# A bf16 product that nobody reads, ahead of each chunk's product in the passes over the edges

## What was changed

In passes whose rows are narrower than 512 (six of the seven), TensorE runs one more product ahead of each chunk's waits. Its weights are 25 columns of the bf16 matrix eTK, its moving data all 416 columns of it, and its result goes to PSUM bank 7 and is read by nobody. The chunks' products take turns over seven banks instead of eight, in the pass of 512 too. The constant MAGIC only moves up in the file.

```diff
     def pass_pe(e, m):
+
+        idle, before = banks.take(m.g, "idle", lo=7, hi=8)
+        if before:
+            e.wait_ge(*of(*before))
         for k in range(KC):
-            ps, before = banks.take(m.g, "added", k)
+            if m.width < 512:
+                e.matmul(idle[0:T, 0:KC], eTK[:, 0:T], eTK, start=True, stop=True)
+            ps, before = banks.take(m.g, "added", k, hi=7)
             if before:
                 e.wait_ge(*of(*before))
             e.wait_ge(*of(m.g, "onehot", k))
...
             e.matmul(ps[0:P, 0:m.full], m.S[k % SRING], m.G[k % RING], start=True, stop=True).then_inc(
                 *put("pass_p", m.g, "summed", k))
+        banks.held[7] = None
```

More of the change, by code:

```diff
@@ L168, in program @@
     zeros = at(41000, D)
+    MAGIC = 12582912.0
     def consts_pool(e):
@@ L1376, in program @@
     ROWS = KC // 4
-    MAGIC = 12582912.0
     HUGE = 3221225472.0
```

## What the kernel has to compute

```python
# layer 1, twice
msg = ew[:, None] * h[src]
agg = jax.ops.segment_sum(msg, dst, num_segments=x.shape[0])
...
# layer 3, three times (rows of 256, 512, 256)
msg = h[src] * norm[:, None]
agg = jnp.zeros_like(h).at[dst].add(msg)
```

## The kernel as it stood

| what | value |
|---|---|
| time, median of 3 | 9619.99 us (9616.29 to 9626.53) |
| the profiled execution's own time | 9617.47 us |
| its span | 9615.6 us |
| mean granted TensorE clock | 0.71 |
| PE busy / PEld busy | 6714.8 us (70%) / 3803.9 us (40%) |
| DVE busy / POOL busy / ACT busy | 4581.6 us (48%) / 3770.5 us (39%) / 1012.5 us (11%) |

### Profiler output for the unedited kernel

The page is one execution under the profiler, slowest core; times in us unless marked ns, Lnnn a source line. Parts: engine busy times, 40 slices in busy tenths (PEclk is TensorE's granted clock), DMA queues, the critical chain, the costliest instruction groups (busy, mean ns, idle before and its releaser), DMA issues. The chain is left out here.

```text
span 9615.6 us, 75343 instructions
## 1 busy us (share of the span) xinstructions
PE 6714.8 (70%) x22881; PEld 3803.9 (40%) x22881; DVE 4581.6 (48%) x10901; ACT 1012.5 (11%) x2360; POOL 3770.5 (39%) x3741
## 2 busy tenths in 40 slices
PE   2795677746667767757577957666677877776695
PEld 1574442324543333336443433245333322433474
DVE  8317446671144444451236476677343477344211
ACT  0111101111110010011122011111000000000121
POOL 0488006633326636622300046500465366564203
PEclk9998655557875665558785566678656999655798
DMA  0121223323513323315301123300232466232344
GB/s 22 36 63 14 70 79 88 94 52 115 143 54 92 92 60 93 93 39 154 90 6 62 72 54 95 88 16 6 87 92 72 127 186 169 84 93 65 124 164 129
DMA packets 338735, 800.84 MB, mean 83 GB/s; under 512 B 113569, under 2 KB 183296, under 8 KB 324174
## 3 DMA queue, kind: packets, MB, share of 16 engines
q0 software_dynamic: 225792, 504.16, 20.0%
q1 hardware_dynamic: 112551, 291.87, 9.0%
HBM read 710.65 MB, written 84.14 MB: 83 GB/s over the span
## 5 line engine op out<-in xcount | busy, mean ns | idle before, releaser
L1790 PE MATMUL bank<-arena 128*125 128x256 f32 (+3 forms) x5824 | 3182.5, 657 | 1118.3 <-DMA arena<-TAB,arena 241.4
L1775 POOL DMA_INDIRECT arena<-TAB,arena x2080 | 1969.2, 947 | 1937.4 <-DMA TAB<-arena 952.1
L1790 PEld LDWEIGHTS bank<-arena 128*125 128x125 f32 x5824 | 1308.5, 277 | 2990.9 <-issue 921.9
L1828 DVE TENSOR_TENSOR arena<-bank,arena 125x256 f32 (+3 forms) x2912 | 1357.9, 466 | 1867.7 <-PE bank L1790 1161.7
L1775 POOL DMA_INDIRECT arena<-TABa,arena x832 | 801.6, 963 | 1751.7 <-SPq L138 1348.9
L1432 POOL DMA_INDIRECT REC<-arena x400 | 510.1, 1275 | 447.3 <-DVE arena L1630 326.0
L1808 DVE TENSOR_SCALAR arena<-arena 128x125 f32<-128x125 f32 x2080 | 651.1, 314 | 50.4 <-DMA TAB<-arena 50.3
L292 PE MATMUL bank<-arena 128*125 128x256 f32 (+2 forms) x1600 | 427.8, 425 | 160.8 <-issue 40.1
L1099 PE MATMUL bank<-arena 128*128 128x250 f32 x2048 | 461.0, 380 | 107.8 <-DVE arena L1230 64.3
L1974 PE MATMUL bank<-arena 125*128 125x100 bf16 (+1 forms) x2496 | 462.2, 322 | 55.1 <-DVE arena L2024 55.0
L1237 DVE COPY arena<-bank 125x512 f32<-125x512 f32 x96 | 66.4, 692 | 899.2 <-PE bank L1113 899.2
(11 more groups left out here) (445 smaller groups left out, 6740.5 us busy)
## 6 DMA issues: line engine op xcount, KB each, us to landing
arena<-L_ffn_pack SPq DMA_DIRECT2D x32, 2054.0 KB, 8.9
arena<-L_ffn_pack SPq DMA_DIRECT2D x64, 1026.0 KB, 6.7
arena<-TAB,arena POOLq DMA_INDIRECT x2080
arena<-SLR SPq DMA_DIRECT2D x52, 500.0 KB
arena<-DLR SPq DMA_DIRECT2D x52, 500.0 KB
arena<-XS SPq DMA_DIRECT2D x96, 250.0 KB
YS<-arena POOLq DMA_DIRECT2D x96, 250.0 KB, 9.9
arena<-TABa,arena POOLq DMA_INDIRECT x832
```

Of the source, the lines that this page charges most:

```text
L1775: e.indirect_dma_start(out=m.G[k % RING][:, 0:m.width], out_offset=None, in_=m.table[:, :], in_offset=bass.IndirectOffsetOnAxis(ap=eidx[:, ...
L1790: e.matmul(ps[0:P, 0:m.full], m.S[k % SRING], m.G[k % RING], start=True, stop=True).then_inc(*put("pass_p", m.g, "summed", k))
L1828: e.tensor_tensor(o, banks.of(m.g, "added", k)[0:P, 0:m.full], o, ALU.add).then_inc(*put("pass_v", m.g, "added", k))
```

## Forecast, written ahead of the run

GpSimd's gather rate, 1.25 us a chunk, plus stalls was taken to bound the passes. Earlier slots saved 78 us, shorter waits and a warm start about 20, delayed products cost about 20: 80 us less, 9540 us, range 9430 to 9650.

## On the chip

The edit cost 4.4% of the run time.

The kernel became slower: 10046.64 us (10043.06 to 10055.1) against 9621.63 us before, a ratio of 1.0444 with a 95% interval of 1.0432 to 1.0455.

What follows compares the result with a forecast made beforehand.

Steps and rivals of the forecast that it cites:

- The idle product fills a chunk's time at the low clock, so the higher clock is granted: Six passes: with a product, about 1.2 us a pair, it fills a chunk's 1.25 us; higher clock for most of a pass.
- The higher clock returns a slot 0.5 us earlier at each stall, 78 us in all: GpSimd's waits for ring slots: pair 0.68 us instead of 1.21, 13 us over 26 stalls per pass, times 6 passes.
- Most of the idle product falls into idle time: TensorE ahead of each chunk's waits: 2496 added products mostly use idle time; delaying some ready chunks costs about 20 us.
- The way named for a slower kernel: Clock stays low, the two products take 1.55 us against 1.25, 0.1 us on each of 2496 chunks: 9870 us; slower 0.14.
- the clock of 0.55: Low end of the granted clock, 0.55 to 0.61, read for passes with rows narrower than 512.
- the 0.33 to 0.57 us of the bf16 product: Time read from another stage for a product of the idle product's shape, 416 bf16 columns.

## Review

### Why the prediction was wrong

The prediction was 9540 us, faster; the kernel took 10046.64 us against 9621.63. The main cause is that the idle product fills TensorE at its low clock level (0.50, that is 1.2 GHz) without raising it. A chunk of edges is one gather by GpSimd, one product by TensorE and one addition by VectorE; in six passes of 416 chunks each the idle product now stands ahead of the chunk's product. In the timeline after, a chunk has 1.14 us for its product and 0.45 us for the idle product, 1.59 us one after the other, where a chunk took 1.42 us before (282 gathers in 400 us). TensorE is busy for the whole of a 400 us stretch, 252 chunks pass in it, and six passes of 416 chunks with 0.17 to 0.18 us more each are about 430 us. Without the idle product, and with nothing else undone, the time is that of before (ratio 0.9999).

**"The idle product fills a chunk's time at the low clock, so the higher clock is granted": this step failed.** That TensorE would be full was right, but time busy in the records isn't what brought the higher clock here. The idle product used 25 x 25 of the array. With the same 416 columns of moving data, on 25 rows and 128 columns of the array the clock stayed at 0.50 and the ratio to before was 1.0434; on 128 rows and 25 columns the clock was 0.81 and the ratio 1.0041; on the whole array 0.83 and 1.0034, and there with data that are mostly zeros 0.81 and 1.0036. So of what was changed in the idle product the rows decided, and not the columns; that its values play no part is shown on 128 rows alone. The chunks' own float32 products are on 128 rows too, fill 1.14 of each 1.59 us, and did not bring the higher clock; why they did not stays open.

The Trainium skill, in "TensorE: Matmul & The Clock Gate", Part 1, "What's actually happening", says that the clock gate is set by how busy the PE has been recently. Read as time busy, this case's trace disagrees: 400 of 400 us busy and 0.50 granted. The measurement decides.

**"The higher clock returns a slot 0.5 us earlier at each stall, 78 us in all": this step failed too, on its own.** A gather needs the buffer (slot) of the product six chunks earlier, and some three microseconds at a time, 26 times in a pass by the prediction, gathers stand still for it. With the idle product on the whole array the clock was 0.83 and a pair of matmuls took 0.67 us instead of 1.22. Still a chunk took 1.44 us (277 gathers in 400 us), and the kernel was 0.34% slower than before. The pass with rows of 512 had already said so in the profile before, at a granted clock of 0.94 and the pace of the others, as the prediction itself noted: the speed of TensorE doesn't set the pace. The 78 us came from taking a stall as a wait for the product to be computed. The timeline of the kernel with the idle product on the whole array shows that it isn't; products first, then additions, then gathers:

```profile
3152.42 0.59 PE L1796 MATMUL bank<-arena 128*125 128x256 f32 x2
...
3153.60 0.67 PE L1796 MATMUL bank<-arena 128*125 128x256 f32 x2 [0.41 <-issue]
```

```profile
3156.45 0.42 DVE L1835 TENSOR_TENSOR arena<-bank,arena 125x256 f32 x1 [2.89 <-PE bank L1796]
...
3160.70 0.42 DVE L1835 TENSOR_TENSOR arena<-bank,arena 125x256 f32 x1 [3.57 <-remote]
```

```profile
3160.82 0.95 POOL L1775 DMA_INDIRECT arena<-TAB,arena  x1 [2.88 <-remote]
```

Counted through the pass, the addition at 3156.45 us is that of the product at 3152.42, and the addition at 3160.70 that of the product at 3153.60, which ended at 3154.27. The gather that needs the same product starts at 3160.82. Both go on together more than 6 us after the records have the product end, so a faster product can't shorten this stall. Four products start in the meantime, at 3153.60, 3154.82, 3157.17 and 3157.85 us, and among the trace's events of the semaphore that tells of these products (some events are missing there) four stand together at 3160.57, 3160.62, 3160.67 and 3160.72 us. This points to a late signal and not to a late product. Nor do the stalls follow VectorE's loading of tile numbers at every sixteenth chunk: in the first attention pass before, counted by the k-th product and the k-th addition, the additions of chunks 12, 29, 41, 54, 66, 78, 91 and 103 start over 2 us after their product has ended, mostly 12 or 13 chunks apart and not 16. What holds the two back wasn't tried and stays open.

**"Most of the idle product falls into idle time": right as far as there was any.** With half its columns it kept TensorE busy for 98% of the stretch at 0.50, and the kernel lost 0.41%. With all its columns it lost 4.44%. That fits a cost that starts where the sum passes the 1.42 to 1.44 us that a chunk takes anyway, and not at the 1.25 us between two undisturbed gathers; no length between half and whole was run. The forms on 128 rows lost 0.34 to 0.41% too, with TensorE busy for only 272 to 318 of 400 us, so their loss does not come from a full TensorE; what it comes from wasn't tried.

**The way named for a slower kernel was the right one, and mis-sized.** It had the clock low, 1.55 us for product and idle product against 1.25 us, and 9870 us, since it counted only 0.1 us of the excess for each of the 2496 chunks. The two took 1.59 us, and all of its excess over 1.42 us counted, 0.17 us, because every other engine then waits for TensorE: the gather's wait rose from 0.30 to 0.65 us.

Three readings of the prediction were off, with no weight in its sum: the clock of 0.55 is that of another pass than those of its rows, which show 0.59 and 0.61; its window for a layer 1 pass begins before that pass and holds 378 of its 416 gathers; and the 0.33 to 0.57 us of the bf16 product are the shortest and the median, the longest being 0.61 us.

### What to carry to other kernels

A product that is there to raise TensorE's clock is best tried on all rows of the array first: here 416 columns on 25 rows left it at 0.50, and 416 columns on 128 rows brought 0.81 to 0.83 in the same place. Before paying for a higher clock, look for a stage of the same kernel that already runs at it; the pass with rows of 512, at 0.94, had the pace of the others (1.43 us a chunk), and the run in which the idle product raised the clock was no faster either (1.44 us a chunk). Idle time of an engine can be filled only up to the period that the stage has on average: here the excess beyond it, 0.17 us, counted in full on every chunk.

### What the runs showed of the hardware that was not expected

- The granted clock followed the rows of the array that the idle product used: 0.50 with 25 rows at 25 or 128 columns, with TensorE busy for 400 of 400 us, and 0.81 to 0.83 with 128 rows at 25 or 128 columns.
- On the whole array, weights with 64 of 16384 values not zero and moving data with about a fifth brought 0.81, against 0.83 with data of which at least half are zeros.
- The stalls of the passes are seen by VectorE and GpSimd at once, 7.1 us after the start of a product that takes 0.67 us in the rows above. They were there with the clock at 0.59 and at 0.83 (from 2900 to 3300 us VectorE's longest wait for a product was 4.9 us before, and 4.8 us with the idle product on the whole array). In the kernel after, with 1.59 us per chunk, the view of waits from 2900 to 3300 us has none over 3.0 us, and nearly all of VectorE's waiting there is an even 0.9 us a chunk:

```profile
DVE arena L1828 <- PE bank L1790: 127.5, 111, 4.9
...
DVE arena L1835 <- PE bank L1796: 101.8, 65, 4.8
...
DVE arena L1835 <- PE bank L1796: 215.5, 234, 3.0
```

The lines are those of before, of the idle product on the whole array, and of after; the columns are the total in us, the times, and the longest in us.
